# A graph network's epilogue on one core: combined vector weights, the second graph product in two column halves, a tree of counts and swaps by transfers

## The edit

The prologue turns `w1v` and multiplies it by `w2v`, so that the epilogue has one matrix `w12v` for the vectors, and applies it with the nodes' sums as the left operand. The sums are stored in another layout, and ScalarE takes two blocks of three. The softplus runs by chunks. The loops' ones are added by GpSimd, the reduction on VectorE becomes a tree of additions between the block updates, the swapped halves come back by transfers instead of VectorE copies, and `N1` is scaled by VectorE instead of ScalarE. The second graph product writes even blocks to output partitions 0 to 63 and odd ones to 64 to 127; the decoder's first matmul adds the two halves, with half the bias in each. PSUM banks are dealt out anew. In the edge loop's start, the second gather of records is issued ahead of the first gather of nodes.

```diff
             for n in range(4):
                 scale_lanes(5 + n)
                 turned_weights(n)
+                if n == 1:
+                    act.wait_ge(s_v12, 1)
+                    act.copy(w1vT[:, :, :].rearrange("p k n -> p (k n)"), psT[:, 0, 0:2 * P]).then_inc(s_v12c, 1)
+                if n == 3:
...
             pool.tensor_scalar(k["w1s"][:, 0, :], k["w1s"][:, 0, :], float(2 * C) ** -0.5, None, ALU.mult)
             pool.tensor_scalar(k["w1s"][:, 1, :], k["w1s"][:, 1, :], float(6 * C) ** -0.5, None, ALU.mult)
-            pool.tensor_scalar(k["w1v"][:, :, :], k["w1v"][:, :, :], float(2 * C) ** -0.5, None, ALU.mult)
+            pool.tensor_scalar(k["w1v"][:, :, :], k["w1v"][:, :, :], float(2 * C) ** -0.5, None, ALU.mult).then_inc(s_scaled, 1)
             pool.tensor_scalar(k["w2s"][:, :], k["w2s"][:, :], float(C) ** -0.5, None, ALU.mult)
-            chain.link(pool.tensor_scalar(k["w2v"][:, :], k["w2v"][:, :], float(C) ** -0.5, None, ALU.mult))
+            pool.tensor_scalar(k["w2v"][:, :], k["w2v"][:, :], float(C) ** -0.5, None, ALU.mult).then_inc(s_scaled, 1)
 
             pool.wait_ge(s_blkt, 1)
             chain.link(pool.tensor_scalar(blkt[:, 0:1], blkt[:, 1:2], 0.0, None, ALU.add))
...
             for n in range(4):
                 turn_weights(n)
+                if n == 1:
+                    pe.wait_ge(s_scaled, 2)
+                    pe.wait_ge(s_htc, NB)
+                    for i in range(2):
+                        last = pe.transpose(psT[:, 0, P * i:P * (i + 1)], k["w1v"][:, i, :], ident[:, :])
+                    last.then_inc(s_v12, 1)
+                if n == 3:
+                    pe.wait_ge(s_v12c, 1)
+                    for i in range(2):
+                        last = pe.matmul(psT[:, 1, C * i:C * (i + 1)], w1vT[:, i, :], k["w2v"][:, :], start=True, stop=True)
+                    last.then_inc(s_v12, 1)
                 place(5 + n)
             for n in range(9, BATCHES):
                 place(n)
...
             pool.addr_align(256, max_nops=8)
-            pool.wait_ge(staged, 1)
-            gather_rec(0)
-            pool.wait_ge(rec_in[0], 16 * GT)
-            gather_node(0)
-            pool.wait_ge(staged, 2)
-            gather_rec(1)
-            pool.wait_ge(rec_in[1], 16 * GT)
-            gather_node(1)
-            for q in range(2, RING):
+            for q in range(2):
                 pool.wait_ge(staged, q + 1)
                 gather_rec(q)
+            for q in range(2):
+                pool.wait_ge(rec_in[q], 16 * GT)
+                gather_node(q)
+                pool.wait_ge(staged, q + 3)
+                gather_rec(q + 2)
             with pool.Fori(0, TURNS) as i:
...
+        pairs = agg.rearrange("p (n s h w) -> p n s h w", n=NB, s=8, h=2)
...
+        SBANK, XBANK = bank[0:3], bank[4:8]
+        TBANK, GBANK = bank[6:8], bank[4:6]
+        L1BANK, L2BANK = bank[0:3], (bank[3], bank[6], bank[7])
+        Y1BANK, Y2BANK, Y3BANK = bank[0:3], bank[4:6], (bank[7], bank[3], bank[6])
...
+        def on_vector(b):
+            return b % 3 == 1
+
+        def taken(b):
+
+            vector = sum(on_vector(i) for i in range(b + 1))
+            return b + 1 - vector, vector
...
-            sp.wait_ge(loops, 1)
+            sp.wait_ge(loops, SB)
             sp.dma_start(swap[0:SW, :, :], AT[SW:P, 0::2, :]).then_inc(swapped, 16)
             sp.dma_start(swap[SW:P, :, :], AT[0:SW, 1::2, :]).then_inc(swapped, 16)
+            sp.wait_ge(sum_dve, 1)
+            sp.wait_ge(sum_pool, 1)
+            sp.wait_ge(swapped, 32)
+            sp.dma_start(AT[0:SW, 1::2, :], swap[0:SW, :, :]).then_inc(restored, 16)
+            sp.dma_start(AT[SW:P, 0::2, :], swap[SW:P, :, :]).then_inc(restored, 16)
...
-            pool.wait_ge(loops, 1)
+            pool.wait_ge(x_zero, 1)
+            for b in range(SB):
+                hf = b * SW // HALF
+                rows = slice(SW * hf, SW * hf + SW)
+                col = b * SW - HALF * hf
+                if col == 0 and b:
+                    pool.wait_ge(loops, b)
+                pool.tensor_tensor(AT[rows, b, col:col + SW], AT[rows, b, col:col + SW], ident[rows, rows],
+                                   ALU.add).then_inc(loops, 1)
+            pool.wait_ge(loops, SB)
+            pool.tensor_scalar(b2c[:, :], b2c[:, :], 0.5, None, ALU.mult).then_inc(b2_half, 1)
+            pool.wait_ge(b2_half, 1)
...
+
+            def scalars(m):
+                c0, w = COLS[m]
+                evicted((c0 + w) // SW - 1)
+                pe.matmul(SBANK[m][:, 0:w], w1s[:, 0, :], sums(0, c0, w), start=True, stop=False)
+                pe.matmul(SBANK[m][:, 0:w], w1s[:, 1, :], sums(1, c0, w), start=False, stop=True).then_inc(s_mm, 1)
 
             for b in range(SB):
                 if b >= 4:
-                    pe.wait_ge(agg_in[b % 2], (b - 4) // 2 + 1)
+                    engine = int(on_vector(b - 4))
+                    pe.wait_ge(agg_in[engine], taken(b - 4)[engine])
                 for c in range(4):
                     last = pe.transpose(bank[4 + b % 4][:, P * c:P * (c + 1)], AGG[:, b, P * c:P * (c + 1)], ident[:, :])
                 last.then_inc(agg_turned, 1)
-            for i in range(2):
-                pe.wait_ge(agg_in[i], SB // 2)
-
-            for m, (c0, w) in enumerate(COLS):
-                pe.matmul(SBANK[m][:, 0:w], w1s[:, 0, :], sums(0, c0, w), start=True, stop=False)
-                pe.matmul(SBANK[m][:, 0:w], w1s[:, 1, :], sums(1, c0, w), start=False, stop=True).then_inc(s_mm, 1)
-            def vectors(m):
-                c0, w = COLS[m]
-                pe.wait_ge(s_in, 3)
+                if b == 11:
+                    scalars(0)
+            scalars(1)
+            scalars(2)
+
+            def rows_v(b):
+                if b >= 4:
+                    pe.wait_ge(x_new, b - 3)
+                x = XBANK[b % 4][:, C:D].rearrange("p (d i) -> p i d", i=3)
                 for i in range(3):
...
+                    pe.matmul(x[:, i, :], sums_of(5 + i, b), w12v[:, 1, :], start=False, stop=True)
+
+            def rows_s(b):
+                pe.wait_ge(soft, [m for m in range(3) if b in OF[m]][0] + 1)
+                pe.matmul(XBANK[b % 4][:, 0:C], ST[:, b * P:(b + 1) * P], w2s[:, :], start=True, stop=True).then_inc(x_mm, 1)
 
             def degrees():
 
                 pe.wait_ge(sum_dve, 1)
                 pe.wait_ge(sum_pool, 1)
-                pe.wait_ge(v_in, 9)
                 for hf in range(2):
                     rows = slice(SW * hf, SW * hf + SW)
+                    for d in range(NB // 2):
+                        pe.matmul(bank[2 * hf][:, TAIL + d:TAIL + d + 1], dsum[rows, d * P:(d + 1) * P],
+                                  onesf[rows, 0:1], start=True, stop=True)
                     pe.matmul(bank[1 + 2 * hf][:, :], onesf[rows, :], dsum[rows, 0:D], start=True, stop=True)
-                    pe.matmul(bank[2 * hf][:, 0:TAIL], onesf[rows, :], dsum[rows, D:HALF], start=True, stop=True)
-                    for d in range(NB // 2):
-                        last = pe.matmul(bank[2 * hf][:, TAIL + d:TAIL + d + 1], dsum[rows, d * P:(d + 1) * P],
-                                         onesf[rows, 0:1], start=True, stop=True)
+                    last = pe.matmul(bank[2 * hf][:, 0:TAIL], onesf[rows, :], dsum[rows, D:HALF], start=True, stop=True)
                 last.then_inc(deg_mm, 1)
 
-            def layer_rows(m):
-
-                pe.wait_ge(soft, 1)
-                pe.wait_ge(v_in, 3 * m + 3)
-                for b in OF[m]:
-                    if b == 6:
-                        degrees()
-                    if b >= 2:
-                        pe.wait_ge(x_new, b - 1)
-                    x, cols = XBANK[b % 2], slice(b * P, (b + 1) * P)
-                    pe.matmul(x[:, 0:C], ST[:, cols], w2s[:, :], start=True, stop=True)
-                    for i in range(3):
-                        last = pe.matmul(x[:, C * (i + 1):C * (i + 2)], VT[:, i, cols], w2v[:, :], start=True, stop=True)
-                    last.then_inc(x_mm, 1)
-
-            vectors(0)
-            vectors(1)
-            layer_rows(0)
-            vectors(2)
-            layer_rows(1)
-            layer_rows(2)
-
+            for b in range(4):
+                rows_v(b)
+            rows_s(0)
+            for b in range(4, NB):
+                rows_s(b - 3)
+                rows_v(b)
+            rows_s(7)
+            rows_s(8)
+            rows_s(9)
+            degrees()
 
             def transposes(b):
                 pe.wait_ge(h_ok, b + 1)
...
                     last = pe.transpose(TBANK[b % 2][:, P * c:P * (c + 1)], H[:, b % 2, P * c:P * (c + 1)], ident[:, :])
                 last.then_inc(tr, 1)
 
...
-            def neighbours(banks, left, rows, m, done):
+            def neighbours(m):
                 c0, w = COLS[m]
                 for b in range(NB):
-                    last = pe.matmul(banks[m][0:rows, 0:w], left[:, b, :], A[:, b, c0:c0 + w],
```

(234 more changed lines are left out.)

42 lines of the change are left out of this document (12 added, 30 removed).

## The computation

```python
def _L0_gnn_ref(x, idx_i, idx_j, f_ij, rcut_ij, r_ij, ...):
    ...                       # x_ij: messages of every edge, from sj, vj, Yv and the filter W
    agg = jax.ops.segment_sum(x_ij, idx_i, num_segments=n)
    S = agg[:, :2 * F] @ (W1_s / np.sqrt(2 * F))
    V = jnp.einsum('nmi,mc->nci', agg[:, 2 * F:8 * F].reshape(n, 2 * F, 3), W1_v) / np.sqrt(2 * F)
    S = shifted_softplus(S)
    S = S @ (W2_s / np.sqrt(C))
    V = jnp.einsum('nci,cd->ndi', V, W2_v) / np.sqrt(C)
    return jnp.concatenate([S, V.reshape(n, 3 * C)], axis=1)

def gcn_conv(x, W, b, src, dst, n):
    h = x @ W.T
    ...                       # deg counts the edges of a node, with a loop of its own
    dinv = jnp.where(deg > 0, deg ** (-0.5), 0.0)
    norm = dinv[s] * dinv[d]
    return jax.ops.segment_sum(h[s] * norm[:, None], d, num_segments=n) + b

def _L1_gnn_ref(x, edge_index, W1, b1, W2, b2, Wd1, bd1, Wd2, bd2, Wd3, bd3):
    h = jax.nn.relu(gcn_conv(x, W1, b1, src, dst, n))      # 512 -> 128
    z = gcn_conv(h, W2, b2, src, dst, n)                   # 128 -> 64
    y = jax.nn.relu(z @ Wd1.T + bd1)                       # 64 -> 128
    y = jax.nn.relu(y @ Wd2.T + bd2)                       # 128 -> 256
    return y @ Wd3.T + bd3                                 # 256 -> 512

h = jnp.maximum(_layernorm(x), 0.0)
x = x + _L0_gnn_ref(h, src, dst, edge_attr_20, edge_weight, edge_attr_3, ...)
h = jnp.maximum(_layernorm(x), 0.0)
x = x + _L1_gnn_ref(h, edge_index, ...)
```

## Baseline

| what | value |
|---|---|
| median of three executions | 777.47 us |
| the profiled execution's own time | 777.15 us |
| its span in the profile | 775.0 us |
| PE busy | 677.8 us, 87% |
| DVE busy | 605.7 us, 78% |
| ACT busy | 506.7 us, 65% |
| POOL busy | 427.4 us, 55% |
| PE busy / span of 640 to 680 us | 35.30 of 40.00 us |
| PE busy / span of 680 to 722 us | 38.29 of 42.00 us |
| PE busy / span of 722 to 775 us | 46.84 of 53.00 us |

### Profiler output for the unedited kernel

One profiled execution on the slowest core, in us unless ns is written; L12 is line 12 of the kernel. 1 busy time (PEld: TensorE's weight loads), 2 busy tenths in 40 slices (PEclk: granted clock), 3 DMA queues, 4 the chain that ended last, 5 costly groups with the idle time before them and its releaser, 6 DMA issues. The chain is left out here.

```text
span 775.0 us, 19517 instructions
## 1 busy us (share of the span) xinstructions
PE 677.8 (87%) x5495; PEld 499.7 (64%) x5572; DVE 605.7 (78%) x1698; ACT 506.7 (65%) x1440; POOL 427.4 (55%) x464
## 2 busy tenths in 40 slices
PE   1578547999999999999999999999999988999997
PEld 0477525767777677777776777777777774884433
DVE  9989725888888889888888888889888849684003
ACT  0698535778878788787887778877877735271120
POOL 4183367777767777677777776776777306100000
PEclk9999958999999999999999999999999989999999
DMA  6543034565555554554545545546557836100003
GB/s 214 194 165 138 9 113 145 163 180 162 157 161 161 166 175 140 163 178 148 178 154 153 187 140 165 175 139 185 157 142 170 102 133 142 28 1 1 0 3 130
DMA packets 33293, 104.98 MB, mean 135 GB/s; under 512 B 7901, under 2 KB 14416, under 8 KB 33016
## 3 DMA queue, kind: packets, MB, share of 16 engines
q0 software_dynamic: 21024, 82.40, 36.6%
q1 hardware_dynamic: 11570, 21.83, 8.9%
q10 hardware_dynamic: 672, 0.43, 0.2%
HBM read 91.81 MB, written 9.54 MB: 131 GB/s over the span
## 5 line engine op out<-in xcount | busy, mean ns | idle before, releaser
L753 POOL DMA_INDIRECT loop_rec<-rec_dram,loop_stage x192 | 189.9, 989 | 98.1 <-issue 52.1
L818 ACT ACTIVATE loop_shot<-loop_hot,loop_rec 128x64 f32<-128x64 f32 x744 | 197.1, 337 | 25.6 <-DVE loop_hot L894 24.5
L1030 PE MATMUL loop_psA<-loop_prod,loop_shot 128*64 128x128 f32 x2604 | 205.0, 277 | 9.9 <-ACT loop_psA L835 6.2
L759 POOL DMA_INDIRECT loop_node<-node_dram,loop_rec x186 | 179.6, 965 | 59.5 <-issue 49.4
L1030 PEld LDWEIGHTS loop_psA<-loop_prod,loop_shot 128*64 128x64 f32 x2604 | 160.3, 137 | 61.2 <-issue 44.8
L922 DVE SCALAR_TENSOR_TENSOR loop_along<-loop_node,loop_rec,loop_along 128x128 f32<-128x128 f32 x372 | 103.1, 347 | 30.2 <-ACT loop_along L825 30.2
L935 DVE TENSOR_TENSOR loop_prod<-loop_psW,loop_node 128x384 f32<-128x384 f32 x186 | 102.0, 548 | 0.0
L931 DVE TENSOR_TENSOR loop_prod<-loop_psW,loop_node 128x256 f32<-128x256 f32 x186 | 78.2, 420 | 22.2 <-PE loop_psW L1020 15.3
L1016 PE MATMUL loop_psW<-bias,ones 128*128 128x512 f32 x186 | 89.5, 481 | 0.4
L1030 PE MATMUL loop_psA<-loop_prod,loop_hot 128*64 128x128 f32 x372 | 81.0, 300 | 0.0
L1030 PE MATMUL loop_psN<-loop_node,loop_khot 128*128 128x128 bf16 (+1 forms) x295 | 65.5, 282 | 12.6 <-issue 11.9
(11 more groups left out here) (249 smaller groups left out, 1146.6 us busy)
## 6 DMA issues: line engine op xcount, KB each, us to landing
end_swap<-AT SPq DMA_DIRECT2D x2, 1600.0 KB, 13.6
loop_rec<-rec_dram,loop_stage POOLq DMA_INDIRECT x192, 2.7
loop_node<-node_dram,loop_rec POOLq DMA_INDIRECT x186
rec_dram<-sort_REC SPq DMA_DIRECT2D x1, 2656.2 KB
node_dram<-sort_X SPq DMA_DIRECT2D x10, 256.0 KB, 2.9
sort_X<-in_x_dram SPq DMA_DIRECT2D x1, 2304.0 KB
end_X<-in_x_dram SPq DMA_DIRECT2D x1, 2304.0 KB
out_dram<-end_YO SPq DMA_DIRECT2D x9, 256.0 KB, 2.0
```

What stands on the lines that cost most here:

```text
L753: pool.indirect_dma_start(out=rec[:, q, j, :], out_offset=None, in_=rec_dram, in_offset=bass.IndirectOffsetOnAxis(ap=stage[:, q, j:j + 1], ...
L759: pool.indirect_dma_start(out=node[:, q, j, :], out_offset=None, in_=node_dram, in_offset=bass.IndirectOffsetOnAxis(ap=rec[:, q, j, DST:DS ...
L818: last = act.activation(shot[:, p, j, c, :], hot[:, p, j, :], ACT.Copy, scale=rec[:, q, j, CO + c:CO + c + 1])
L1030: return pe.matmul(dst, left, right, start=False, stop=False, skip_group_check=True)
```

## On the chip

The edit saved 3.5% of the run time.

| | before | after |
|---|---|---|
| median of four executions | 776.84 us | 749.37 us |
| lowest to highest | 775.71 to 777.75 us | 748.35 to 750.98 us |
| span of the profiled execution | 775.0 us | 747.9 us |
| granted TensorE clock over the span | 0.976 | 0.979 |

The ratio is 0.9649, 95% interval 0.9625 to 0.9672: 27.5 us less. The two traces divide it as follows; each boundary is a piece of the chain of waits, before and after.

The account below looks back on a forecast made before the run. The change was taken to act on the path behind the edge loop, from 629.0 us, with VectorE's reduction rather than TensorE holding its first half. Sum: 777.5 - 8 - 11 - 2 - 0.5 = 756 us, range 748 to 765.

Parts of the forecast that it names:

- Second graph product: Second layer's second graph product: upper and lower output halves overlap at 512 columns, 21.85 us become about 11, 11 us less.
- First half of the epilogue: Epilogue up to the second layer's first transposes: softplus no longer waits for VectorE's reduction; transposes near 671 us, 8 us earlier.
- To the first graph product: From transposes to first graph product, 15.9 us: stays about as long, ScalarE losing the scaling of N1 but getting row roots.
- The transfers back: Epilogue, swapped halves' return: begin at 666.5 us, take 13.6 us if as before, land near 681, off the path.
- Stalls in the second layer and decoder: Between the second layer's stages and in the decoder: fewer stalls give 2 us.
- the gathers and the prologue: Early gathers in the edge loop's start and extra work in the prologue: taken as -0.5 us together.
- The way to the slower side: Epilogue: halves don't overlap at 512 columns (+11), late, slower transfers back start first product 10 us later; about 778 us; slower 0.02.

## Review

### Why the prediction was right, and where one term failed

The forecast was 756 us, within 748 to 765, and faster at 0.96. The time was 749.37 us. Its two large terms held, a third was mis-sized.

**The main cause.** The change is 27.5 us faster mainly for three reasons: the second graph product's two output halves run side by side (10.5 us in the traces), the first half of the epilogue is shorter (9.35 us in the traces, of which 4.6 come back when VectorE's one long reduction stands ahead of the softplus sums again, and up to 2.9 come and go with the clock in unchanged code), and the edge loop's first record gathers arrive earlier (5 to 6 us). Another 2.7 us went behind the first graph product.

**Second graph product: 11 us forecast, 10.4 measured.** The step was that 64-column matmuls whose outputs alternate between the halves of the partitions overlap, since twelve such instructions in the edge loop took 0.82 us where 0.109 us each in series would be 1.31. It held at 512 columns: 21.85 us became 11.48. With all blocks written to one half again, the changed kernel took 760.53 us instead of 749.37 (ratio to the kernel before 0.9768 against 0.9649) and the product 21.98 us. The Trainium skill, page "TensorEngine Tiling (Array Packing)", section "Key Properties", says that tiles operate independently and that different ones can run weight loads and matmuls in parallel; the trace agrees, with 60 instructions in 11.48 us instead of 21.98.

**First half of the epilogue: 8 us forecast, 9.35 measured.** The forecast took VectorE for the engine that ends this half after the change, and the chain agrees in its last part: up to 650.4 us it runs over TensorE, from there to 659.5 us over updates, statistics and the tree. It put the first transposes at 671 us; they came at 664.6, of which 5.05 us are the earlier start. With the reduction put back ahead of the softplus the transposes started 4.6 us later, counted from the epilogue's start, and the kernel took 753.51 us (4.1 us more by medians, 1.6 by ratios, with intervals that overlap). The remaining 4.7 us of the 9.35 were not isolated. By the traces 2.5 of them lie ahead of the reduction: it began 15.47 us behind the epilogue's start in the kernel before, and 12.98 us in the changed kernel with the reduction put back. Candidates are the loops' ones on GpSimd, the dropped passes and copies of the vectors, and the clock: in the kernel before, the sums were turned in 11.89 us at a granted clock of 0.75, and in the same code with only the gathers moved in 9.12 us at 1.00. That kernel's transposes started 47.13 us behind the epilogue's start, not 49.98, and against it the change takes 6.5 us from this half instead of 9.35. The forecast's 8 lies between the two.

**To the first graph product: "about as long", 15.90 us before and 16.27 after.** Held. The scaling on VectorE and the row roots on ScalarE both fitted in.

**The transfers back: landing right by luck, start and length wrong.** The step put their start at 666.5 us and their length at 13.6 us, so that they would land near 681, off the path. The 13.6 us was a misreading: it is the median of the two transfers out, which landed after 10.0 and 17.3 us, and both have to be in. The two back were issued at 659.5 and 660.1 us and took 11.9 and 20.5; the later one landed at 680.63, as the last thing that the first product waited for. Two errors cancelled; TensorE stood idle for 0.68 us.

**Stalls in the second layer and decoder: 2 us forecast.** The stretch from the first product to the end fell by 13.07 us, of which the overlap is 10.4; the other 2.7 us are this term. TensorE stood idle for 8.7 of the 80.1 us before and for 6.3 of the 67.0 us after, so 2.4 of them are idle time that went, as the step had it.

**The failed term: the gathers and the prologue as -0.5 us.** It was worth -5 to -6. The sequence alone, put into the kernel before, made it 5.7 us faster (771.78 against 777.5 us), and taken out of the changed kernel made that 5.9 us slower (755.29). The prediction took the start of the loop for small change and put no wait of TensorE there into its sum: TensorE waited 15.2 us in three waits for record gathers before and 6.9 after, while 4.2 us of waiting for VectorE came in their place. Before, the second record group was issued behind three gathers of nodes, and the third and fourth behind the next three. Without this term's miss the forecast is 751 us.

**The way to the slower side** needed halves that don't overlap and a first product ten microseconds late. Neither came, though the transfer of 20.5 us shows that the second condition wasn't empty: begun at the 666.5 us of the forecast, 7 us later, with all else as it was, it would have ended the wait 7 us later.

### What to carry to other kernels

Where a product leaves half of the output partitions unused, give neighbouring matmuls opposite halves and let the next stage add them: here that stage cost nothing (1.06 us against 1.05). A loop that is full in its steady state can still wait in its first turns (15.2 us here, and 5 to 6 us of time came back); list the waits of the bounding engine there, and issue first-level gathers that need nothing ahead of the second-level ones (here the second record group ahead of the first nodes, and the third and fourth one step earlier). And cut one long operation in a shared queue into pieces placed between the short ones that others wait for, but judge its worth by the wait it ends, not by its length: a reduction of 13.4 us put back moved the transposes by 4.6. Where a list gives a median for several transfers, look up the last one.

### What was not expected of the hardware

- **Overlap beyond one neighbour.** With four even blocks followed by four odd ones, about four matmuls overlapped at a single switch: 16 instructions in 5.35 us, which take 6.96 in series and 7.01 when all write one half. The Trainium skill, page "TensorE: Matmul & The Clock Gate", section "The mechanism", has matmuls start and end strictly in program order. By that rule one switch would save one matmul at most, 0.435 us; the trace shows 1.6, with seven matmuls in 0.9 us around the switch where two or three stand elsewhere. How the engine does it isn't shown by any run here.
- **The way back is slower than the way out.** Two transfers of 1,600 KB each, issued together, carry half of the partitions' counts into the other half, and the later one landed in 17.3 us in all three kernels in which nothing else was being loaded then. The two that bring them back stay within their half of the partitions, and the later one took 20.1 to 20.5 us in all six kernels that have them. In the changed kernel the way out, issued 6 us behind the load of x, took 19.4. What makes the difference wasn't tried.
- **An addition on GpSimd all but stands still beside an addition of two SBUF operands on VectorE.** GpSimd's 18 additions of 128x256 (ns, shortest/median/longest), in the changed kernel, in the kernel before, and in the changed kernel with the one reduction put back:

```profile
L1258 POOL TENSOR_TENSOR end_dsum<-end_dsum,AT x18: 722/727/2643, 631.5 to 649.0; 128x256 f32<-128x256 f32 x18
```

```profile
L1219 POOL TENSOR_TENSOR end_dsum<-end_dsum,AT x18: 725/728/1852, 645.3 to 660.2; 128x256 f32<-128x256 f32 x18
```

```profile
L1258 POOL TENSOR_TENSOR end_dsum<-end_dsum,AT x18: 722/728/732, 630.5 to 644.2; 128x256 f32<-128x256 f32 x18
```

  In the changed kernel two of them took 2.6 us, and each of the two had begun just behind one of the tree's first two additions on VectorE:

```profile
637.03 2.15 DVE L1569 TENSOR_TENSOR end_Y<-AT 128x1920 f32<-128x1920 f32 x1
637.13 2.64 POOL L1258 TENSOR_TENSOR end_dsum<-end_dsum,AT 128x256 f32<-128x256 f32 x1
...
639.70 2.15 DVE L1569 TENSOR_TENSOR end_Y<-AT 128x1920 f32<-128x1920 f32 x1
639.85 2.59 POOL L1258 TENSOR_TENSOR end_dsum<-end_dsum,AT 128x256 f32<-128x256 f32 x1
```

  The one of 1,852 ns in the kernel before ran beside VectorE's addition of the two parts of the softplus, also two SBUF operands (at 658.01 us, 1.53 us long). Beside the reduction, which has one SBUF input, none took more than 736 ns. The Trainium skill, page "GPSIMD Engine Reference", section "Specifications", says that GpSimd shares its SBUF interfaces with VectorE and contends with VectorE instructions of two SBUF inputs. The traces agree: 2.6 and 1.9 us against 0.73. It cost no time here, since GpSimd's sum was ready by 650 us and used at 659.5.
